# Norms, roots, factors and squares of a batch loop divided into parts and placed by new tables

**Profile.** How to read it: one execution, slowest core, us unless ns; L and a number is a source line. 1 busy time by engine, 2 the same in 40 slices (tenths; PEclk the granted TensorE clock), 3 DMA queues, 4 the chain that set the end, 5 groups by cost and what they waited for, 6 DMA issues and landing times. The chain is left out here.

```text
span 1641.0 us, 25003 instructions
## 1 busy us (share of the span) xinstructions
PE 1317.2 (80%) x6232; PEld 600.1 (37%) x6233; DVE 900.1 (55%) x2614; ACT 794.6 (48%) x1191; POOL 335.7 (20%) x494
## 2 busy tenths in 40 slices
PE   5447698799988799997998995109999999999950
PEld 2222233234322234332342232105666666666630
DVE  4675655644677654656537333532555555555556
ACT  1215667587667567676688874102222222222210
POOL 4002002000040311023030223040333333323230
PEclk9667799799998789998899998558999999999985
DMA  2133123132303231333053301142443424441137
GB/s 94 77 39 72 19 55 39 17 48 52 72 1 65 40 67 66 38 65 40 5 126 41 65 1 68 48 160 77 136 139 89 137 88 139 136 138 45 54 136 307
DMA packets 72034, 127.29 MB, mean 78 GB/s; under 512 B 10672, under 2 KB 42032, under 8 KB 68880
## 3 DMA queue, kind: packets, MB, share of 16 engines
q1 hardware_dynamic: 62112, 100.34, 25.7%
q0 software_dynamic: 6960, 19.54, 3.5%
q10 hardware_dynamic: 2880, 6.42, 1.0%
HBM read 184.45 MB, written 33.43 MB: 133 GB/s over the span
## 5 line engine op out<-in xcount | busy, mean ns | idle before, releaser
L655 ACT ACTIVATE probs<-ps 128x1024 f32<-128x1024 f32 x512 | 506.8, 1026 | 169.1 <-PE ps L778 164.8
L778 PE MATMUL ps<-qS,kS 97*128 97x512 bf16 x1024 | 317.2, 403 | 19.3 <-ACT probs L655 15.1
L1279 PE MATMUL ps<-w,xT 128*128 x640 | 290.6, 597 | 0.4 <-issue 0.4
L793 PE MATMUL ps<-probs,vh 128*32 128x512 f32 x2048 | 290.1, 640 | 0.1
L970 DVE TENSOR_REDUCE gmax<-ps 128x2 f32<-128x512 f32 x256 | 168.4, 687 | 185.0 <-PE ps L726 182.5
L778 PEld LDWEIGHTS ps<-qS,kS 97*128 97x128 bf16 x1024 | 82.9, 101 | 261.7 <-ACT probs L655 191.1
L1279 PEld LDWEIGHTS ps<-w,xT 128*128 128x128 f32 x640 | 116.3, 192 | 117.2 <-issue 117.2
L1318 ACT ACTIVATE gate<-ps 128x512 f32<-128x512 f32 x80 | 47.8, 597 | 226.4 <-PE ps L1279 226.4
L1298 PE MATMUL ps<-w2b,hT 128*128 x640 | 151.6, 380 | 1.6 <-ACT hT L1322 1.6
L726 PE MATMUL ps<-kgD,pq 97*128 97x512 bf16 x256 | 98.2, 414 | 53.7 <-DMA kgD<-kgp 27.8
L1298 PEld LDWEIGHTS ps<-w2b,hT 128*128 128x128 f32 x640 | 115.4, 190 | 14.9 <-issue 2.6
(11 more groups left out here) (237 smaller groups left out, 1496.2 us busy)
## 6 DMA issues: line engine op xcount, KB each, us to landing
w<-w_t SPq DMA_DIRECT2D x160, 512.0 KB
w2b<-w_t SPq DMA_DIRECT2D x80, 512.0 KB
qS<-pq SPq DMA_DIRECT2D x96, 128.0 KB
kS<-pq SPq DMA_DIRECT2D x96, 128.0 KB, 7.0
xt<-xs SPq DMA_DIRECT2D x80, 136.0 KB, 2.1
gm<-ln_g SPq DMA_DIRECT2D x80, 128.0 KB
bt<-ln_b SPq DMA_DIRECT2D x80, 128.0 KB
Xn<-x SPq DMA_DIRECT2D x4, 1024.0 KB, 5.2
```

Of the source, the lines that this page charges most:

```text
L655: act.activation(probs[:, n % PSLOTS, :], ps[:, 2 * (n % 2):2 * (n % 2) + 2, :].rearrange("p a n -> p (a n)"), ACT.Exp, scale=SCALE).then_ ...
L778: last = pe.matmul(ps[:, 2 * (n % 2) + half, :], kS[0:ROWS, g % 2, h, k * P:(k + 1) * P], qS[0:ROWS, g % 2, h, half * 512:(half + 1) * 512 ...
L793: last = pe.matmul(ps[32 * h:32 * h + 32, 4 + half, :], vh[:, b % 2, k, at:at + 32], probs[:, (kk * HQ + h) % PSLOTS, half * 512:(half + 1 ...
L1279: last = pe.matmul(ps[:, 2 + 2 * (u % 2) + k, :], xT[:, u % 2, c * P:(c + 1) * P], w13[:, buf, (k * DC + c) * F:(k * DC + c + 1) * F], sta ...
```

**Old kernel.**

| | value |
|---|---|
| median of 3 runs | 1647.29 us (1643.58 to 1650.24) |
| profiled execution | 1642.82 us, span 1641.0 us, mean granted clock 0.89 |
| PE busy | 1317.2 us (80%) |
| VectorE (DVE) busy | 900.1 us (55%) |
| ScalarE (ACT) busy | 794.6 us (48%) |
| loop, first to last exponential | 125.1 to about 995 us |

**Reference program.**

```python
mod = (_silu(L0_c) @ L0_wmod).reshape(...)          # six rows of 256 per batch
h = _layernorm(x) * (1 + ca) + sa
x = x + ga * _L0_attn_ref(h, Wq, Wk, Wv, Wo)
h = _layernorm(x) * (1 + cb) + sb
x = x + gb * _L0_ffn_ref(h, router_w, router_b, w1, w2, w3, ln_g, ln_b)

def _L0_attn_ref(x, Wq, Wk, Wv, Wo):
    v = _log_map(mu, x)               # clip, x0 = sqrt(1 + sum(sp**2) + EPS), arccosh, scale
    q = proj_h(v @ Wq.T)              # per head: clip, x0 = sqrt(1 + sum(sp**2) + EPS)
    k = proj_h(v @ Wk.T)
    vv = (v @ Wv.T) by heads
    sc = (-q0 * k0 + q[1:] @ k[1:]) / dh ** 0.5
    out = softmax(sc) @ vv
    return _project(_exp_map(mu, out @ Wo.T))   # roots, cosh, sinh, clip, x0
```

**Patch.** Entries that were one piece get several: the layer norms (ln1, hstats) seven, the roots of the log map (ln3) five, the squares (square, rsquare) four, the head roots (x0) four, top three, and ln4, gain1, gain2, apply, x0r two. `inverse_root` is replaced in the loop by `root_begin` and `root_better`, and the small operands get buffers of their own for the rows (index 0) and for what follows the attention (index 1). The numbers of instructions and their shapes stay as they were, but for the clip in apply, which is done in halves. The tables give each part a step, and move other entries too.

```diff
     ROWS_AT = {
-        "ln1": (56,),
+        "ln1": (54, 55, 56, 57, 58, 59, 60),
         "ln2": (71,),
-        "square": (76,),
-        "ln3": (81,),
+        "square": (73, 74, 75, 76),
+        "ln3": (78, 79, 80, 81, 82),
         "log": (84,),
-        "ln4": (92,),
+        "ln4": (87, 92),
     }
     HEADS_AT = {
-        "xt": (23, 27, 28, 30),
-        "qk": (31, 36, 41, 46, 51, 56, 61, 66),
-        "hsquare": (35, 40, 45, 48, 55, 60, 65, 70),
-        "norms": (37, 46, 47, 52, 57, 62, 67, 72),
-        "v": (42, 52, 56, 72),
-        "x0": (73,),
+        "xt": (19, 22, 23, 24),
+        "qk": (31, 36, 41, 46, 51, 52, 61, 66),
+        "hsquare": (35, 40, 45, 48, 55, 60, 65, 69),
+        "norms": (34, 46, 47, 52, 57, 62, 68, 72),
+        "v": (39, 46, 53, 69),
+        "x0": (73, 74, 76, 81),
     }
     FIRST_ROWS_AT = {
-        "ln1": (1,),
-        "ln2": (17,),
-        "square": (20,),
-        "ln3": (24,),
-        "log": (28,),
-        "ln4": (34,),
+        "ln1": (4, 5, 6, 7, 8, 9, 10),
+        "ln2": (21,),
+        "square": (20, 21, 22, 23),
+        "ln3": (23, 24, 25, 26, 27),
+        "log": (33,),
+        "ln4": (28, 33),
     }
     FIRST_HEADS_AT = {
-        "xt": (35, 36, 37, 38),
-        "qk": (42, 46, 51, 55, 60, 64, 69, 73),
+        "xt": (37, 38, 39, 40),
+        "qk": (43, 47, 52, 56, 61, 65, 70, 74),
         "hsquare": (44, 48, 53, 57, 64, 66, 71, 75),
-        "norms": (52, 56, 61, 65, 70, 74, 79, 83),
-        "v": (58, 67, 76, 85),
-        "x0": (83,),
+        "norms": (52, 56, 61, 61, 70, 74, 79, 83),
+        "v": (54, 62, 72, 81),
+        "x0": (84, 85, 86, 87),
     }
     AFTER_AT = {
         "ht": (8, 9, 10, 10),
         "loadx": (11,),
-        "wo": (13, 16, 19, 22),
+        "wo": (13, 17, 19, 22),
         "wsquare": (18, 21, 24, 27),
-        "gain1": (33,),
-        "exps": (39,),
-        "gain2": (39,),
-        "apply": (48,),
-        "rsquare": (54,),
-        "x0r": (59,),
-        "res": (60,),
-        "hstats": (88,),
-        "hscale": (93,),
+        "gain1": (30, 34),
+        "exps": (36,),
+        "gain2": (40, 42),
+        "apply": (50, 52),
+        "rsquare": (51, 52, 53, 54),
+        "x0r": (59, 60),
+        "res": (64,),
+        "hstats": (85, 87, 88, 89, 90, 91, 93),
+        "hscale": (89,),
         "st": (110, 112, 112, 113),
         "route": (115,),
-        "soft": (114,),
-        "top": (120,),
-        "rank": (123,),
+        "soft": (115,),
+        "top": (118, 119, 120),
+        "rank": (124,),
         "pos": (124,),
-        "send": (122,),
+        "send": (123,),
     }
-    MEANS_AT = (1, 3, 3, 6, 7, 7, 11, 11, 13, 14, 15, 16, 18, 20, 21, 22)
-    SHIFT_AT = 23
+    MEANS_AT = (1, 2, 3, 6, 7, 8, 10, 11, 12, 13, 13, 16, 16, 18, 19, 20)
+    SHIFT_AT = 22
     PARTS_AT = (24, 25, 26)
-    LAST_PARTS_AT = (27, 29, 30)
+    LAST_PARTS_AT = (27, 28, 29)
...
+                    def root_begin(y, r, h):
+                        dve.tensor_scalar(h, y, -0.5, None, ALU.mult)
+                        seq(dve.tensor_scalar(r.bitcast(I32), y.bitcast(I32), 1, None, ALU.logical_shift_right))
+                        seq(dve.tensor_scalar(r.bitcast(I32), r.bitcast(I32), -1.0, float(0x5F3759DF), ALU.mult, ALU.add))
+
+                    def root_better(r, h, t):
+                        seq(dve.tensor_tensor(t, r, r, ALU.mult))
+                        seq(dve.tensor_tensor(t, t, h, ALU.mult))
+                        seq(dve.scalar_tensor_tensor(r, t, 1.5, r, ALU.add, ALU.mult))
...
+                    def normalize(part, src, dst, k):
+                        y, r, h, q = (small[:, k, j, 0:NT] for j in range(4))
+                        stats, means = stat[:, k, :, :], mv[:, k, :, :]
+                        if part in (0, 1):
+                            for t in range(4 * part, 4 * part + 4):
+                                dve.bn_stats(stats[:, t, :], src[:, t, :])
+                        elif part == 2:
...
+                        elif part == 3:
+                            root_begin(y, r, h)
+                            root_better(r, h, q)
+                        elif part == 4:
+                            root_better(r, h, q)
+                            root_better(r, h, q)
+                        else:
+                            for t in range(4 * (part - 5), 4 * (part - 5) + 4):
+                                dve.tensor_scalar(dst[:, t, :], src[:, t, :], means[:, t, 0:1], r[:, t:t + 1],
+                                                  ALU.subtract, ALU.mult)
...
                         if what == "ln1" and g >= 1:
-                            dve.wait_ge(next_in, 32 * g + 16)
-                            normalize(Xn, Xn)
-                            dve.sem_inc(row_stats, 1)
+                            if i == 0:
+                                dve.wait_ge(next_in, 32 * g + 16)
+                            normalize(i, Xn, Xn, 0)
+                            if i == 6:
+                                dve.sem_inc(row_stats, 1)
...
                         elif what == "rsquare":
-                            act.wait_ge(r_clipped, g + 1)
-                            for t in range(NT):
+                            act.wait_ge(r_clipped, 2 * g + 1 + i // 2)
+                            for t in (2 * i, 2 * i + 1):
```

More of the change, by code:

```diff
@@ L389, in adaln_kernel @@
             gtmp = tensor(attn, "gtmp", [P, NT, HQ])
-            stat = tensor(attn, "stat", [P, NT, 6])
-            mv = tensor(attn, "mv", [P, NT, 2])
+            stat = tensor(attn, "stat", [P, 2, NT, 6])
+            mv = tensor(attn, "mv", [P, 2, NT, 2])
+            small = tensor(attn, "small", [P, 2, 4, 2 * NT])
             NR = NT * 2 * H
@@ L527, in _ @@
                     for step, what, g, i in SCHEDULE:
-                        if what == "ln1" and g >= 1:
+                        if what == "ln1" and g >= 1 and i == 6:
                             pool.wait_ge(row_stats, g + 1)
@@ new lines, in root_better @@
+                    def root_better(r, h, t):
+                        seq(dve.tensor_tensor(t, r, r, ALU.mult))
+                        seq(dve.tensor_tensor(t, t, h, ALU.mult))
+                        seq(dve.scalar_tensor_tensor(r, t, 1.5, r, ALU.add, ALU.mult))
+                    xy, xr, xh, xq = (small[:, 0, j, :] for j in range(4))
+                    wy, wr, wh, wq = (small[:, 1, j, :] for j in range(4))
+                    def normalize(part, src, dst, k):
[5 more added lines that the diff above has]
+                        elif part == 2:
+                            dve.drain()
+                            for t in range(NT):
+                                dve.bn_aggr(means[:, t, :], stats[:, t, :])
+                            dve.drain()
+                            seq(dve.tensor_scalar(y, means[:, :, 1], LN_EPS, None, ALU.add))
+                        elif part == 3:
[8 more added lines that the diff above has]
+                                                  ALU.subtract, ALU.mult)
+                            if part == 6:
+                                dve.drain()
@@ L856, in _ @@
                     dve.wait_ge(next_in, 16)
-                    normalize(Xn, Xn)
+                    for part in range(7):
+                        normalize(part, Xn, Xn, 0)
                     dve.wait_ge(weights_in, 6 * 16)
@@ L896, in entry @@
                             z, zc, t0 = (sm[:, j, :] for j in range(3))
[L897 to L913, removed]
+                            if i == 0:
+                                dve.wait_ge(rows_squared, 4 * g + 4)
+                                seq(dve.tensor_scalar(xy[:, 0:NT], sx[:, :], 1.0, EPS, ALU.add, ALU.add))
+                                root_begin(xy[:, 0:NT], xr[:, 0:NT], xh[:, 0:NT])
+                                root_better(xr[:, 0:NT], xh[:, 0:NT], xq[:, 0:NT])
+                            elif i == 1:
+                                root_better(xr[:, 0:NT], xh[:, 0:NT], xq[:, 0:NT])
+                                root_better(xr[:, 0:NT], xh[:, 0:NT], xq[:, 0:NT])
+                                seq(dve.tensor_tensor(z, xr[:, 0:NT], xy[:, 0:NT], ALU.mult))
+                            elif i == 2:
+                                seq(dve.tensor_scalar(zc, z, ACOSH_MIN, None, ALU.max))
+                                dve.tensor_tensor(log_dir[:, :], z, zc, ALU.subtract)
+                                seq(dve.tensor_scalar(t0, zc, 1.0, None, ALU.add))
+                                seq(dve.scalar_tensor_tensor(xy[:, 0:NT], zc, -1.0, t0, ALU.add, ALU.mult))
+                                seq(dve.tensor_tensor(t0, log_dir[:, :], log_dir[:, :], ALU.mult))
+                                seq(dve.tensor_tensor(t0, sx[:, :], t0, ALU.subtract))
+                                seq(dve.tensor_scalar(xy[:, NT:2 * NT], t0, EPS, None, ALU.max))
+                            elif i == 3:
+                                root_begin(xy, xr, xh)
```

(109 more changed lines are left out.)

**Effect.** Faster: a run takes 4.1% less time than it did.

| | before | after |
|---|---|---|
| median of 4 runs | 1645.43 us | 1576.07 us |
| ratio, 95% interval | | 0.9585 (0.9567 to 0.9604) |
| profiled execution: span | 1641.0 us | 1577.7 us |
| loop, first to last exponential | 869.1 us | 803.7 us |
| loop: PE busy, and the rest of the loop | 768.4 and 100.7 us | 740.6 and 63.2 us |

A forecast was written before the change was run, and what follows sets the result against it. In the loop TensorE waits for PSUM banks that VectorE empties, held back by VectorE's lumps. From 1647 us, less 30 for waits, 8 for clock and 2 for the tail, plus 4 for new waits: 1611 us, range 1588 to 1637 us.

The forecast's parts named there:

- The mechanism: Batch loop: VectorE's norm and root lumps set most of PE's 50.6 us of waits; pieces would take 30 us away.
- the sum: Whole kernel: 1647 - 30 - 8 + 4 - 2 = 1611 us, for gaps, clock, new waits and tail.
- its rival: Stretches of maxima: about 108 pieces each hold a bank 0.6 us more, costing 65 us, about 1662 us; slower 0.09.
- the waits on kgD, held to stay: Loop: PE's waits on kgD transfers, 19.5 us, are DMA and stay mostly.
- the clock, 8 us forecast: Loop: fewer gaps help the granted clock, 0.81 on average from 500 to 600 us; 8 us gained over the loop.
- 4 us of new waits: Above all batch 1: first piece of ln4 at step 28, its logarithm only at step 33; about 4 us lost.
- squaring half of the rows earlier: Tail after the loop: half of the rows squared earlier, gaining 2 us.

**Why the prediction was right in direction and too small.**

The kernel was forecast at 1611 us with a range of 1588 to 1637 us; it took 1576.07, below the range.

**The mechanism held.** The forecast said that norms and roots, run as one lump on VectorE, held back the bank copies TensorE waits for, and that pieces with those copies between them would take 30 us off the 50.6 us of such waits. These waits (on maxima, split and bank copies) came to about 18 us after the change, 32.7 us less. With the divided entries alone the kernel took 1611.0 us beside 1647.0, and with all other entries moved but the lumps kept, 1640.5.

**The main cause is the division together with earlier maxima and shift.** With the divided entries and only the steps of the group maxima and the shift changed, the kernel took 1576.4 us beside 1642.8 (ratio 0.9595), the gain of the whole change (0.9585). The full change with these two back at their old steps took 1606.6 us. No gain beyond run-to-run differences is left for the other moves (transposes, head products, values, copies). No run moved the maxima without the shift, so which of the two counts more stays open.

**The step that failed first: the sum had no term for the maxima and the shift.** It gave the tables' other moves nothing, without a reason. Once the norms are in pieces, pieces come due in the steps just before the shift; with the divided entries alone TensorE waited 28.8 us for the shift's operand, against 5.4 us before the change and 9.8 us after all of it. Two steps between the last maxima and the shift, where there had been one, and earlier maxima took about 33 us off the time (ratio to the kernel before 0.9794 with the divided entries alone, 0.9595 with these two added): 18.1 us of gaps in the loop and 14.2 us of TensorE's busy time. The forecast named as its rival that pieces would hold banks in the stretches of maxima and cost 65 us. With the divided entries alone the waits on maxima fell, 24.9 to 11.8 us, and it was the shift that pieces held up, by 23.4 us. That the forecast and this run both give 1611 us is luck: in the run the waits on kgD, held to stay, fell by 15.4 us, and the shift took more than that back.

**The largest term that was mis-sized: the clock, 8 us forecast, 27.8 us of busy time measured.** The same 4184 matmuls of the loop took 768.4 us busy before and 740.6 after, while the mean granted clock rose from 0.91 to 0.96. Of the busy time, counted in windows of 0.5 us, 110.9 us fell to the lower level before and 56.9 us after. A second score matmul behind a first added 0.22 us at the upper level (0.38 to 0.60 us) and 0.42 us at the lower one (0.59 to 1.01 us). If work takes half as long at the upper level, an estimate from these, the 54.0 us less are worth 27.0 us. Waits were the usual occasion: TensorE stood still until 545.4 us before the change, 8.0 us, the clock fell to 0.50 meanwhile, and it stayed there through the next 11 us, of which TensorE was busy for 10.2. The Trainium skill says in TensorE: Matmul & The Clock Gate, in the section on HAM oscillation, that a wait for DMA between bursts of matmuls can send the clock back to half rate, and the next burst starts there; the trace agrees in that stretch. But gaps are not all of it. Three stretches at the lower level before (from 577, 796 and 980 us) and three after (from 542, 740 and 914 us) began in or just behind the 32 matmuls of a batch's router (128x16, 3.6 to 4.8 us in all), with TensorE busy in all of the 5 us ahead. And with all other entries moved but the lumps kept, the loop had more gaps than before (110.9 us against 100.7) and yet 11.5 us less busy time. No run set the clock apart from the gaps.

**The gaps were mis-sized too, by one misread row.** The loop without a matmul fell from 100.7 to 63.2 us, 37.6 us less, where the forecast had 30 off and 4 us of new waits. The 19.5 us of waits that the trace puts down to the transfers of the group sums (kgD) were held to be DMA time that would mostly stay. They fell to 6.2 us in the change and to 4.0 us when only the second norm was divided. From the last write of the transfer's input to the matmul there were 3.7 us at either time; what came late was that input, written by VectorE 14.7 us after the transposes began, behind the norm, and 9.0 us after them in the changed kernel. Against this gain stand the longer waits on the shift, 4.4 us, and the new ones below.

**Small terms.** A new wait in batch 1 was forecast at 4 us, because the first part of the row scaling is due five steps ahead of its logarithm. Two new waits came in batch 1's rows, 2.7 and 4.2 us, on the copies of the split, but not for that reason. VectorE was busy all the while: parts of the root ran one behind another from 178.39 to 183.85 us, and the row scaling (L956) began only at 186.83 us, when the logarithm (L588) had been there since 185.0 us (timeline after):

```profile
183.65 0.20 DVE L951 RECIPROCAL log_inv<-sm 128x8 f32<-128x8 f32 x1
184.00 0.69 DVE L1001 TENSOR_REDUCE kgf<-ps 64x128 f32<-64x512 f32 x1
...
184.80 0.21 ACT L588 ACTIVATE log_of<-log_arg 128x8 f32<-128x8 f32 x1
...
186.83 0.17 DVE L956 TENSOR_SCALAR sm<-log_of 128x8 f32<-128x8 f32 x1
```

In the tail, squaring half of the rows earlier was to give 2 us. The head of the tail was 0.9 us shorter (40.4 to 39.5 us from the last exponential to the root of the final projection), and the whole stretch after the loop showed no gain (646.8 and 649.9 us in the two profiles).

**What to carry to other kernels.**

On an engine that runs in order and frees the buffers of the bottleneck, a long chain of short instructions can cost by its length in one piece, though its busy time is the same in pieces: cut it, and then look at what the pieces now stand in front of. Here the cut alone gave half, and moving the maxima and the shift by one or two steps gave the rest. A wait that ends on a DMA is only DMA time if its input was ready early; follow the transfer back to the instruction that wrote it. Where the records show a lower TensorE clock behind gaps in its work, the gaps cost more than their own length, so the gain is to be sized by the work done at that clock too.

**What the runs showed of the hardware.**

Two things had not been expected. The first is how much of the loop ran at the lower clock: 148 us before, with 100.7 us of the loop between matmuls, and 66 us after, with 63.2 us. A single wait of 8.0 us was followed by 11 us at that level, and the clock also fell in or just behind the 32 router matmuls of each of the three batches that the loop routes, with no gap in the 5 us ahead.

The second is that some VectorE instructions slow while GpSimd scales rows. In the kernel before, the bf16 cast of the split (L963) took 0.43 us as a rule and 0.85 us under GpSimd's L553:

```profile
535.48 6.14 POOL L553 TENSOR_TENSOR Hrows<-Hrows,mod 128x256 f32<-128x256 f32 x8 [40.38 <-DVEq L848]
535.56 0.69 DVE L957 TENSOR_REDUCE kgf<-ps 64x128 f32<-64x512 f32 x1 [0.19 <-issue]
536.27 0.69 DVE L959 TENSOR_TENSOR rest<-ps,pq 128x512 f32<-128x512 f32 x1
...
537.04 0.63 DVE L960 CAST kgp<-kgf 64x128 bf16<-64x128 f32 x1
537.70 0.85 DVE L963 CAST pq<-rest 128x512 bf16<-128x512 f32 x1
538.62 1.06 DVE L964 TENSOR_TENSOR pq<-rest,pq 128x512 bf16<-128x512 f32 x1
```

Undisturbed, the last three take 0.22, 0.43 and 0.69 us; the two that read PSUM keep their 0.69 us. The Trainium skill says in GPSIMD Engine Reference, section Specifications, that GpSimd shares its SBUF interfaces with VectorE and contends with VectorE instructions in a two-port performance mode or with two SBUF inputs. The rows agree for the subtraction, whose two inputs lie in SBUF (1.06 us against 0.69); the casts slow down too (0.85 us against 0.43), but no row shows in which mode they run. In the changed kernel all 32 of these casts take 0.43 us, where GpSimd's scaling no longer falls on the split. DVE's busy time in the loop fell by 10.6 us (482.0 to 471.4), in which this has a part that no run measured by itself.
